# Attention with alternating biased and plain heads: another order of the kinds, and one 512-column product with the values per key tile

## The edit

A tuple gives the kind of each of the four buffers, in the order biased, plain, plain, biased, and every place that took the parity of the step looks there. The product with the values, which was made in two halves of 256 queries, one after the second pair of score tiles and one after the fourth, is made in one piece of 512 queries at the place of the first half.

```diff
+KIND = (0, 1, 1, 0)
...
-                    src = qk_dram[u % 2][side].rearrange("n (p s) d j q -> n s (d j) p q", s=2)
+                    src = qk_dram[KIND[u]][side].rearrange("n (p s) d j q -> n s (d j) p q", s=2)
...
-                        o_norm(n, (n + 1) % 2, (n + 1) // 2)
+                        o_norm(n, KIND[(n - 1) % 4], (n + 1) // 2)
...
                 ins = pe.matmul(dst, stk[at:at + MROW, u, 1, pair, P * q:P * (q + 1)], stk[at:at + MROW, u, 0, pair, :],
-                                start=True, stop=u % 2 == 1)
-                if u % 2 == 1:
+                                start=True, stop=KIND[u] == 1)
+                if KIND[u] == 1:
                     ins.then_inc(sm["s_ready"], 1)
...
-                if step % 2 == 0:
+                if KIND[step % 4] == 0:
...
-            def weighted(step, kt, half):
+            def weighted(step, kt):
 
                 u = step % 4
-                if half == 0:
-                    pe.wait_ge(sm["st_free"], 16 * step + 4 * kt + 4)
-                    if kt == 0:
-                        pe.wait_ge(v_done[u], step // 4 + 1)
-                        pe.wait_ge(sm["o_evac"], step + 1)
-                q = slice(S // 2 * half, S // 2 * (half + 1))
+                pe.wait_ge(sm["st_free"], 16 * step + 4 * kt + 4)
+                if kt == 0:
+                    pe.wait_ge(v_done[u], step // 4 + 1)
+                    pe.wait_ge(sm["o_evac"], step + 1)
                 for h in range(G):
-                    ins = pe.matmul(bank(6)[VW * h:VW * (h + 1), q], vb[:, u, kt, h, :],
-                                    a_buf[:, (4 * step + kt) % A_BUFS, h, q], start=kt == 0 and half == 0, stop=kt == QT - 1 and half == 1)
-                if half == 1:
-                    ins.then_inc(sm["a_free"], 1)
+                    ins = pe.matmul(bank(6)[VW * h:VW * (h + 1), :], vb[:, u, kt, h, :],
+                                    a_buf[:, (4 * step + kt) % A_BUFS, h, :], start=kt == 0, stop=kt == QT - 1)
+                ins.then_inc(sm["a_free"], 1)
...
                     if kt == 1:
                         score_pair(n, kt, 2)
-                    weighted_behind(n, kt, 0)
+                    weighted_behind(n, kt)
                     if kt != 1:
                         score_pair(n, kt, 2)
                     score_pair(n, kt, 3)
-                    weighted_behind(n, kt, 1)
                     if kt == 0 and n + 1 < STEPS:
                         max_t(n + 1)
...
-    for u in (0, 2):
+    for u in (0, 3):
         stk_c[:BIAS, u, 0] = kside[:, None, :]
```

More of the change, by code:

```diff
@@ L337, in spread_v @@
                 gp.tensor_copy(vb[:, u, :, :, 0:DH].rearrange("p k h c -> p k h c"),
-                               vc[:, u % 2, bg].rearrange("p k (h c) -> p k h c", h=G)).then_inc(v_done[u], 1)
+                               vc[:, KIND[u], bg].rearrange("p k (h c) -> p k h c", h=G)).then_inc(v_done[u], 1)
             def split(step):
@@ L962, in _ @@
             o_inv(STEPS)
-            o_norm(STEPS, 1, B * NG)
+            o_norm(STEPS, KIND[(STEPS - 1) % 4], B * NG)
             early_stats2(0)
@@ L1135, in score_t @@
                 ins = pe.matmul(bank(st_bank(step, kt, pos)), stk[at:at + MROW + PARTS, u, 0, pair, P * kt:P * (kt + 1)],
-                                stk[at:at + MROW + PARTS, u, 1, pair, :], start=True, stop=u % 2 == 1)
-                if u % 2 == 1:
+                                stk[at:at + MROW + PARTS, u, 1, pair, :], start=True, stop=KIND[u] == 1)
+                if KIND[u] == 1:
                     ins.then_inc(sm["st_ready"], 1)
@@ L1275, in score_pair, with weighted_behind @@
                     out_product(O_AT.index(r))
-            def weighted_behind(n, kt, half):
+            def weighted_behind(n, kt):
                 if kt > 0:
-                    weighted(n, kt - 1, half)
+                    weighted(n, kt - 1)
                 elif n > 0:
-                    weighted(n - 1, QT - 1, half)
+                    weighted(n - 1, QT - 1)
             def step(n):
@@ L1304, in _ @@
                 step(n)
-            for half in range(2):
-                weighted(STEPS - 1, QT - 1, half)
+            weighted(STEPS - 1, QT - 1)
             def h_products(b, f):
```

## The computation

```python
def _mha(x, wq, wk, wv, wo, bias):
    b, s, dm = x.shape
    dh = dm // H
    q = (x @ wq).reshape(b, s, H, dh)
    k = (x @ wk).reshape(b, s, H, dh)
    v = (x @ wv).reshape(b, s, H, dh)
    scores = jnp.einsum('bqhd,bkhd->bhqk', q, k) / np.sqrt(dh) + bias
    a = jax.nn.softmax(scores, axis=-1)
    o = jnp.einsum('bhqk,bkhd->bqhd', a, v).reshape(b, s, dm)
    return o @ wo
...
o1 = _mha(nx, grid_wq, grid_wk, grid_wv, grid_wo, gb)   # gb = -|i-j|
o4 = _mha(nx, sem_wq, sem_wk, sem_wv, sem_wo, sb)       # sb = 0
```

## Where the time went without the edit

| | before |
|---|---|
| time, median of 3 | 307.31 us (307.1 to 308.54) |
| profiled execution: time / span | 306.07 us / 304.3 us |
| TensorE busy (PE) | 286.2 us, 94% |
| VectorE busy (DVE) | 235.3 us, 77% |
| ScalarE busy (ACT) | 195.5 us, 64% |
| PE / DVE / ACT busy in 118 to 134 us | 15.91 / 14.91 / 14.30 us of 16 |
| L1159, product with the values, PE | x1024, 81.0 us; 20% of the chain of waits |
| L734, row maximum, DVE | x256, 159.8 us, 679 ns each |
| L555, exponential, ACT | x256, 137.5 us, 592 ns each |

### Its profile

How to read it: one execution, slowest core, us unless ns; L and a number is a source line. 1 busy time by engine, 2 the same in 40 slices (tenths; PEclk the granted TensorE clock), 3 DMA queues, 4 the chain that set the end, 5 groups by cost and what they waited for, 6 DMA issues and landing times.

```text
span 304.3 us, 7112 instructions
## 1 busy us (share of the span) xinstructions
PE 286.2 (94%) x2783; PEld 151.2 (50%) x2783; DVE 235.3 (77%) x527; ACT 195.5 (64%) x375; POOL 96.1 (32%) x148
## 2 busy tenths in 40 slices
PE   8789998989999999999989999999998899998984
PEld 4456754523433434434424434434446767577773
DVE  3766696889899999899899899895306699666572
ACT  1585345878898898898888898889682421341401
POOL 4134111028777031051461962285000101203110
PEclk9999999999999999999999999999999999999998
DMA  7896954901101210110110110100000000000011
GB/s 247 209 301 200 367 177 136 280 4 56 56 25 32 57 52 5 56 54 3 56 53 3 56 55 10 48 4 0 3 0 2 0 3 0 0 3 0 0 37 36
DMA packets 17949, 20.41 MB, mean 67 GB/s; under 512 B 1942, under 2 KB 16858, under 8 KB 17502
## 3 DMA queue, kind: packets, MB, share of 16 engines
q1 hardware_dynamic: 17916, 19.96, 22.0%
HBM read 10.84 MB, written 6.82 MB: 58 GB/s over the span
## 4 chain that ended last, share of the span: by engine, by line
PE 69%; DVE 12%; ACT 8%; SPq 4%; issue 2%; DMA 2%; POOL 1%; POOLq 0%; ACTq 0%; DVEq 0%
PE ps L1159 20%; PE ps L1112 14%; PE ps L1135 6%; PE ps L1063 5%; ACT parts L555 3%; PE ps L1172 3%; SPq L269 3%; PE ps L1121 3%; PE ps L1144 2%; PE ps L1315 2%; PE ps L1250 2%; PE ps L1012 2%; DVE mneg L734 2%; DMA stk<-mrow 2%; PE ps L1046 2%
## 5 line engine op out<-in xcount | busy, mean ns | idle before, releaser
L734 DVE TENSOR_REDUCE mneg<-ps 128x1 f32<-128x512 f32 x256 | 159.8, 679 | 19.6 <-PE ps L1121 16.9
L555 ACT ACTIVATE parts<-ps 128x512 f32<-128x512 f32 x256 | 137.5, 592 | 27.5 <-PE ps L1144 15.0
L1135 PE MATMUL ps<-stk 63*128 63x512 bf16 x256 | 87.2, 384 | 1.2 <-ACT kv L535 0.7
L1112 PE MATMUL ps<-stk 60*128 60x512 bf16 x256 | 83.8, 383 | 3.4 <-DMA stk<-mrow 1.5
L1159 PE MATMUL ps<-parts,vb 128*32 128x256 f32 x1024 | 81.0, 391 | 0.2 <-ACT oev L546 0.2
L1112 PEld LDWEIGHTS ps<-stk 60*128 60x128 bf16 x256 | 21.1, 93 | 57.3 <-issue 27.2
L1144 PE MATMUL ps<-cb 64*128 64x128 bf16 x256 | 33.4, 215 | 0.0
L348 POOL CAST mprt<-mneg 128x16 bf16<-128x16 f32 x16 | 3.4, 213 | 92.5 <-DVE mneg L734 69.0
L1121 PE MATMUL ps<-cb 64*128 64x128 bf16 x256 | 32.1, 215 | 0.0
L1159 PEld LDWEIGHTS ps<-parts,vb 128*32 128x32 f32 x1024 | 20.6, 108 | 21.8 <-issue 9.7
L1135 PEld LDWEIGHTS ps<-stk 63*128 63x128 bf16 x256 | 22.4, 93 | 9.0 <-ACT parts L555 4.9
(11 more groups left out here) (162 smaller groups left out, 366.8 us busy)
## 6 DMA issues: line engine op xcount, KB each, us to landing
kv<-kv SPq DMA_DIRECT2D x2, 896.0 KB
stk<-qk_gk SPq DMA_DIRECT2D x16, 96.0 KB, 2.3
stk<-qk_gq SPq DMA_DIRECT2D x16, 96.0 KB, 2.3
stk<-qk_sk SPq DMA_DIRECT2D x16, 96.0 KB, 2.2
stk<-qk_sq SPq DMA_DIRECT2D x16, 96.0 KB, 2.3
stk<-mrow SPq DMA_DIRECT2D x64, 3.0 KB
wc<-pk_c SPq DMA_DIRECT2D x1, 1024.0 KB, 6.1
qk_gk<-parts SPq DMA_DIRECT2D x2, 384.0 KB, 3.8
```

The lines of the kernel that those rows point to most:

```text
L555: act.activation(a_buf[:, (4 * n + kt) % A_BUFS, h, :], bank(st_bank(n, kt, pos)), ACT.Exp) \
L734: dve.tensor_reduce(mneg[:, step % 2, r:r + 1], bank(s_bank(step, r)), AX.X, ALU.max, negate=True) \
L1112: ins = pe.matmul(dst, stk[at:at + MROW, u, 1, pair, P * q:P * (q + 1)], stk[at:at + MROW, u, 0, pair, :], start=True, stop=u % 2 == 1)
L1135: ins = pe.matmul(bank(st_bank(step, kt, pos)), stk[at:at + MROW + PARTS, u, 0, pair, P * kt:P * (kt + 1)], stk[at:at + MROW + PARTS, u, 1 ...
```

## A guess before measuring

The prediction took TensorE to bound the sixteen attention steps, VectorE close behind. About 0.5 us saved in each of fourteen steps, 7 us in all, should bring the kernel to 300.5 us, range 296.5 to 305.0.

## Measured

New time over old: 1.0204, so slower.

The changed kernel takes 312.55 us (median of 4, 312.03 to 313.88) against 307.21 us before; the ratio is 1.0204, with a 95% interval of 1.0166 to 1.0242. It is slower by 5.3 us by the medians and by 6.3 us by the ratio (0.0204 x 307.2). The profiled execution has a span of 310.2 us, 5.9 us more than before.

What follows compares the result with a forecast made beforehand.

Steps and rivals of the forecast that it cites:

- A full burst takes 0.99 us instead of 1.14: Product with the values on TensorE: one 512-column piece saves 0.15 us per key tile, 9.6 us over sixteen steps.
- TensorE would need 10.4 us per step, above VectorE's 10.0, so about 0.5 us per step reach the end: Softmax attention steps: TensorE falls from 10.97 us, still sets the step; fourteen steps gain 7 us in all.
- The order removes no work; it lets the saved time count in every step: New order of kinds: each step carries one biased, one plain; takes away part of VectorE's waiting, no separate size.
- The last two steps give little, the rest is untouched: Last two of sixteen attention steps follow ScalarE's exponentials and gain little; the rest of the kernel stays the same.
- The strongest way to end slower: Burst of 1 us empties three score banks; 0.2 us lost at each of 56 tiles, 311 us; chance of slower 0.05.

## Afterwards

### Why the prediction was wrong

The main cause: one undivided stretch (burst) of 1.00 us of product with the values is longer than three banks of scores, and three of transposed scores, can bridge. VectorE and ScalarE run dry in it, for 0.74 and 0.83 us at the place read, and then TensorE waits for a bank before it may go on to the next burst. With the product divided again into halves of 256 columns with scores between them, and the new order kept, the kernel took 308.82 us instead of 312.55; with both halves of 256 columns moved to one place it took 313.3 us again; and with the undivided product in the old order it took 311.08 us. The second, smaller cause is the new order of kinds: alone it makes the kernel 0.64% slower, 2.0 us.

Point by point:

- "A full burst takes 0.99 us instead of 1.14": right. It takes 1.00 us (119.48 to 120.47 is 0.99, 116.76 to 117.76 is 1.00). The reason given, wider matmuls, was not it: sixteen matmuls of 256 columns back to back take 1.00 us too.
- "TensorE would need 10.4 us per step, above VectorE's 10.0, so about 0.5 us per step reach the end": this is the step that failed. The two sums of work are fair. VectorE's is 10.2 us. From the trace of the new order with the halves apart (a lone pair 0.43, two 0.65, three 0.99 us, four by extension 1.2 to 1.3), with four bursts of 1.00 and the two transpositions of 0.32 and 0.59 us, I estimate TensorE's own work in a changed step at 10.0 to 10.2 us, even less than forecast. But a step isn't the larger of two sums. The step read in the trace took 11.41 us (10.97 before), because two engines with three banks between them and nearly equal work wait for each other in turn: in this step VectorE idles 1.20 us, in gaps of 0.23, 0.74 and 0.23 us after three of its four bursts, and TensorE, by that estimate, 1.2 to 1.4 us at other moments. In the kernel before VectorE idled 0.76 us a step; the 0.44 us more are what a step lost. The round that sets the time between two bursts where the banks have run empty (1.00 burst, 0.54 to the first maximum, 0.69 maximum, 0.06 release, 0.43 last pair, sum 2.72 us) could be worked out before: every term of it but the burst stood in the trace of before. With the row maximum taken over half of the keys (0.42 us) the round fell to 2.45 us and the kernel to 306.65 us, while the same shortening gained only 2.0 us in the kernel before (per step 0.40 against 0.09 us). The same round through ScalarE, with an exponential of 0.60 us, is 2.62 us and stayed so.
- "The order removes no work; it lets the saved time count in every step": wrong too, by 2 us. Alternating heavy and light steps was no loss to be had back: the kernel before has 10.97 us between the transpositions of one kind of step and 10.87 of the other. With the halves apart, the order adds TensorE time where a pair of scores stands alone: 0.43 us mixed, against 0.44 biased and 0.32 plain, three times per step. That this makes the 2 us is read from rows and their sum, 0.15 us per step; no run shows it by itself, and with the undivided product, where one pair per step stands alone, what the order costs stays open.
- "The last two steps give little, the rest is untouched": right. From the sixteenth transposition to the end it is 94.19 us before and 94.59 after.
- The strongest way to end slower was the right one: it named the emptied banks and 311 us, and the kernel took 312.55. That the number came so near is luck: its 0.2 us lost per tile beyond the gain was worked out from no row, and about 2 of the 5 to 6 us come from the order, which it left out. It went with a chance of 0.05, for no reason in the profile: nothing there showed that three banks cover 1.00 us plus the 0.54 and 0.69 us that a refill takes.

The Trainium skill, "Perfetto Trace Analysis", Optimization Strategy, says that the same gap repeating on the engine that should be saturated can mean too little PSUM for the next tile. The trace after agrees: a gap of 0.23 to 0.24 us before the fourth score after a burst, with VectorE as releaser, comes again at the same place of most steps (107.66, 119.05, 130.45 us).

### What to carry to other kernels

Where a producer and a consumer are about equally loaded and a few banks stand between them, don't take the larger sum of work; write out the round through the banks: the longest stretch in which the producer makes nothing, plus the time until its first new tile is consumed, plus what it must still make before the next stretch. Joining small pieces of other work into one long piece saves its changeovers (0.14 us here) and pays with that round: with the halves apart such a key tile takes 1.22 + 1.23 = 2.45 us, which less the 0.14 is 2.31 us, and the round takes 2.72, so 0.41 us are waiting. Write the round out for every consumer: here the one through ScalarE was only 0.10 us shorter than the one through VectorE. And two matmuls that run side by side on halves of the array took as long as the longer of them when they stood alone (0.43 us mixed, 0.44 both long), so mixing a long kind with a short kind gains nothing for such a pair.

### What the runs showed of the hardware

- An f32 product of 512 columns for four 32-column groups takes the same 1.00 us as eight matmuls or as sixteen of 256 columns. Split in two with scores between the halves it takes 2 x 0.57 us, so going from the scores' half-height pairs to it and back once more costs 0.14 us.
- A 512-column bf16 score pair on the two row halves, where one half has two more products of 128 columns, takes 0.43 us when it stands alone, as long as if both halves had them.
- A VectorE maximum over every second of 512 f32 columns in PSUM takes 0.42 us against 0.69 over all of them. No maximum over 256 neighbouring columns was run, so what the stride itself costs isn't shown.
